# Two attentions over diagonals: order of outputs and spreads on TensorE, fillers, and who makes the products

## What was changed

In the third layer VectorE makes no products any more in units 2 and 3 (it made its own diagonal's and one pair's in each), and GpSimd makes all of them. TensorE's spread of the second half goes ahead of the outputs of the unit before, and 20 filler matmuls follow the scores of unit 1. In the second layer the first outputs of the unit before always stand between the two halves of the spread, the last ones follow the second half, scores of the unit after next come last, and 12 fillers stand behind the spreads of unit 0.

```diff
     def on_dve(u):
-        return 2 if u == 0 else 1
+        return (2, 1, 0, 0)[u]
+
+    def own_on_dve(u):
+        return u < 2
...
+    def own_product(eng, u):
+
+        return eng.tensor_tensor(prod[:, :, 0, :], q[:, :, SU * u:SU * (u + 1)], kp[:, :, PAD + SU * u:PAD + SU * (u + 1)], ALU.mult)
+
+    dve_products = [sum(own_on_dve(v) + on_dve(v) for v in range(u + 1)) for u in range(NU)]
+    pool_products = [sum(1 - own_on_dve(v) + npairs(v) - on_dve(v) for v in range(u + 1)) for u in range(NU)]
...
                     pool.wait_ge(g["scores"].sem, g["scores"].at(u))
+                if not own_on_dve(u):
+                    own_product(pool, u).then_inc(g["pool_products"].sem, 1)
                 for p in range(on_dve(u), npairs(u)):
                     products(pool, u, p).then_inc(g["pool_products"].sem, 1)
...
                 if u + 1 < NU:
                     score(u + 1)
                 if u:
+                    spread(u, 1)
                     out_start(u - 1)
-                    spread(u, 1)
                     out_end(u - 1)
+                else:
+                    keep_clock(c, pe, 20, bank=7)
...
                 if u + 1 < NU:
                     divide(u + 1)
-                if u + 2 < NU:
-                    multiply_own(u + 2)
-                    multiply_pairs(u + 2)
                 if u:
                     residual(u - 1)
...
@@ second layer, TensorE @@
                 spread(u, 0)
                 if u == 0:
                     score(1)
-                if u == NU - 1:
+                if u:
                     out_start(u - 1)
                 spread(u, 1)
+                if u:
+                    out_end(u - 1)
+                else:
+                    keep_clock(c, pe, 12, bank=7)
                 if u + 2 < NU:
                     score(u + 2)
-                if 0 < u < NU - 1:
-                    out_start(u - 1)
-                if u:
-                    out_end(u - 1)
             out_start(NU - 1)
             out_end(NU - 1)
```

More of the change, by code:

```diff
@@ L1805, in products @@
                                  windows(kp[:, :, at:at + SU], o), ALU.mult)
-    dve_products = [sum(1 + on_dve(v) for v in range(u + 1)) for u in range(NU)]
-    pool_products = [sum(npairs(v) - on_dve(v) for v in range(u + 1)) for u in range(NU)]
+    def own_product(eng, u):
+        return eng.tensor_tensor(prod[:, :, 0, :], q[:, :, SU * u:SU * (u + 1)], kp[:, :, PAD + SU * u:PAD + SU * (u + 1)], ALU.mult)
+    dve_products = [sum(own_on_dve(v) + on_dve(v) for v in range(u + 1)) for u in range(NU)]
+    pool_products = [sum(1 - own_on_dve(v) + npairs(v) - on_dve(v) for v in range(u + 1)) for u in range(NU)]
     weighted = [sum(2 * npairs(v) for v in range(u)) for u in range(NU + 1)]
@@ L1967, in multiply_own @@
                     dve.wait_ge(g["scores"].sem, g["scores"].at(u))
-                dve.tensor_tensor(prod[:, :, 0, :], q[:, :, SU * u:SU * (u + 1)], kp[:, :, PAD + SU * u:PAD + SU * (u + 1)],
-                                  ALU.mult).then_inc(g["dve_products"].sem, 1)
+                own_product(dve, u).then_inc(g["dve_products"].sem, 1)
             def multiply_pairs(u):
```

## The computation

```python
# third layer: every query sees itself and the keys 1, 2, 4, ..., 128 places before it
def fenwick_mask(T):
    m = np.zeros((T, T), dtype=bool)
    for i in range(T):
        j = i + 1
        while j <= T:
            m[i, j - 1] = True
            j += j & -j
        step = 1
        while i - step >= 0:
            m[i, i - step] = True
            step *= 2
    m &= np.tril(np.ones((T, T), dtype=bool))
    return jnp.asarray(m)
attn = jnp.einsum('bhtd,bhsd->bhts', q, k) * scale
attn = jnp.where(mask[None, None], attn, -jnp.inf)
attn = jax.nn.softmax(attn, axis=-1)
out = jnp.einsum('bhts,bhsd->bhtd', attn, v)
...
# second layer: the attended axis is the batch of 8
scores = jnp.einsum('ibhd,jbhd->ijbh', q, k) / np.sqrt(D_K)
```

## Baseline

| | |
|---|---|
| median of three runs | 1583.7 us |
| profiled execution, its own time | 1589.02 us |
| its span in the trace | 1587.3 us |
| TensorE matmul busy | 1422.1 us (90%) |
| VectorE busy | 1010.1 us (64%) |
| ScalarE busy | 815.8 us (51%) |
| GpSimd busy | 603.4 us (38%) |
| units of the second layer's attention | 663 to 718 us of the span |
| units of the third layer's attention | 846 to 925 us of the span |

### One profiled run, no edit

How to read it: one execution, slowest core, us unless ns; L and a number is a source line. 1 busy time by engine, 2 the same in 40 slices (tenths; PEclk the granted TensorE clock), 3 DMA queues, 4 the chain that set the end, 5 groups by cost and what they waited for, 6 DMA issues and landing times. The chain is left out here.

```text
span 1587.3 us, 30377 instructions
## 1 busy us (share of the span) xinstructions
PE 1422.1 (90%) x10625; PEld 692.3 (44%) x10680; DVE 1010.1 (64%) x2034; ACT 815.8 (51%) x1532; POOL 603.4 (38%) x767
## 2 busy tenths in 40 slices
PE   7988899999999999878987898999978799979997
PEld 5766623333354443435643452222244333433354
DVE  5777578888363221374556758999667677457736
ACT  4555537777633332404542044788854467446737
POOL 7112347878503567240034531101021355135521
PEclk8999969999999999978997798999996989898979
DMA  2000453211210000001000036321010531153100
GB/s 104 2 0 0 138 159 119 53 46 30 78 46 0 0 1 0 1 0 40 26 7 1 0 131 193 98 61 46 16 32 9 170 102 51 38 175 103 47 1 27
DMA packets 82521, 85.44 MB, mean 54 GB/s; under 512 B 7372, under 2 KB 68044, under 8 KB 81900
## 3 DMA queue, kind: packets, MB, share of 16 engines
q1 hardware_dynamic: 79160, 76.32, 15.7%
q10 hardware_dynamic: 3264, 7.87, 1.3%
HBM read 51.06 MB, written 32.51 MB: 53 GB/s over the span
## 5 line engine op out<-in xcount | busy, mean ns | idle before, releaser
L1528 ACT ACTIVATE arena<-ps 128x1024 f32<-128x1024 f32 x256 | 262.1, 1025 | 91.1 <-PE ps L1406 84.1
L1391 PE MATMUL ps<-k_stack,q_stack 49*128 49x512 bf16 x512 | 201.4, 403 | 17.9 <-issue 7.1
L1406 PE MATMUL ps<-q_stack,k_stack 51*128 51x256 bf16 x1024 | 198.7, 280 | 1.0 <-issue 0.5
L1543 DVE CUSTOM_DVE_ANT_0 small<-ps,mask_b 128x512 bf16<-128x512 f32 x256 | 171.2, 689 | 34.8 <-PE ps L1391 33.3
L1546 DVE TENSOR_REDUCE small<-ps 128x1 f32<-128x512 f32 x256 | 164.4, 686 | 15.7 <-PE ps L1391 10.3
L1430 PE MATMUL ps<-arena,v_pad 128*32 128x256 f32 x2048 | 163.4, 393 | 1.1 <-ACT arena L1528 1.1
L1709 ACT ACTIVATE arena<-ps 128x384 f32<-128x384 f32 x256 | 117.8, 488 | 78.9 <-PE ps L1634 78.2
L1732 DVE TENSOR_REDUCE small<-ps 128x6 f32<-128x768 f32 x128 | 120.7, 955 | 52.4 <-PE ps L1612 51.1
L1133 POOL TENSOR_SCALAR_AFFINE_SELECT arena<-arena 128x256 f32<-128x256 f32 x256 | 102.3, 407 | 124.4 <-ACT arena L1709 124.0
L2865 POOL TENSOR_TENSOR arena<-arena 128x512 f32<-128x512 f32 x64 | 79.7, 1266 | 94.0 <-ACT arena L2760 94.0
L2791 DVE TENSOR_TENSOR arena<-ps,arena 128x512 f32<-128x512 f32 x64 | 44.3, 691 | 102.4 <-PE ps L2708 102.3
(11 more groups left out here) (369 smaller groups left out, 3105.8 us busy)
## 6 DMA issues: line engine op xcount, KB each, us to landing
q_stack<-q_scratch SPq DMA_DIRECT2D x128, 96.0 KB
k_stack<-k_scratch SPq DMA_DIRECT2D x64, 192.0 KB
k_stack<-k_scratch SPq DMA_DIRECT2D x64, 96.0 KB
k_scratch<-arena SPq DMA_DIRECT2D x6, 768.0 KB, 3.6
arena<-in_ctxT SPq DMA_DIRECT2D x8, 512.0 KB, 6.3
k_scratch<-arena SPq DMA_DIRECT2D x14, 256.0 KB, 3.3
k_scratch<-arena SPq DMA_DIRECT2D x6, 512.0 KB, 4.5
arena<-in_ctxT SPq DMA_DIRECT2D x12, 256.0 KB, 3.0
```

The costliest lines, as they stand in the source:

```text
L1391: pe.matmul(ps[:, t, :], c.q_stack[par][64 * e:64 * e + ROW_MAX, pr, t * P:(t + 1) * P], c.k_stack[par][64 * e:64 * e + ROW_MAX, pr, :], s ...
L1406: mm = pe.matmul(ps[:, bank, (ch % 2) * S:(ch % 2 + 1) * S], c.k_stack[prv][64 * e:64 * e + ROWS, pr, ch * P:(ch + 1) * P], c.q_stack[prv] ...
L1528: act.activation(buf.probs[j % 8], ps[:, bank:bank + 2, :].rearrange("p a n -> p (a n)"), ACT.Exp, scale=scale).then_inc(g["probs"].sem, 1)
L1543: dve.tensor_tensor_reduce(buf.junk[t], ps[:, t, :], c.mask_b[:, M_X + t * SC:M_X + (t + 1) * SC], 1.0, FLOOR, op0=ALU.add, op1=ALU.max, a ...
```

## Expected

No engine was taken as full: in both stages VectorE, GpSimd and TensorE wait for each other in turn. Gains of 5.5 (third layer), 3.5 (second layer) and 0.5 (fillers) sum to 9.5 us, from 1583.7 to about 1574 us, range 1569 to 1579.5.

## Timing with the edit

The kernel needs nearly the same time, 0.46% less.

The changed kernel took 1574.07 us, the median of 20 runs (1557.52 to 1582.36); the kernel before took 1579.19 us in 20 runs beside them (1572.98 to 1589.56). The medians lie 5.1 us apart. The ratio is 0.9954, with a 95% interval from 0.9935 to 0.9972: 7.3 us less, between 4.4 and 10.3; it leaves out two slow executions of the changed kernel, those over 1.5% above its fastest. The 1583.7 us from which the prediction started was the median of only three runs, and 4.5 us above that of 20.

A forecast was written before the change was run, and what follows sets the result against it.

The forecast's parts named there:

- The spread ahead of the outputs, third layer: Third layer's attention: spread(u, 1) no longer behind the first outputs; outputs end 7 us earlier, 5.5 us taken as gain.
- Products on GpSimd "nearly free": Third layer, units 2 and 3: GpSimd makes VectorE's products too, done at 875.5, where scores(2) start anyway at 875.25.
- the weighing 3 to 4 us earlier: Third layer: with the products off VectorE, the weighing of each unit starts 3 to 4 us earlier.
- alone brings little: Third layer: the earlier weighing by itself gains little, as scores(2) don't move; no size given.
- GpSimd's five products: Third layer: three products took 7.47 us; with two more, one of half size, GpSimd needs about 11.2 us.
- Second layer, outputs moved into the wait behind the spread: Second layer's attention: outputs of 3.73 us move into the wait behind spread(1, 0); saves 3.7 us, 3.5 kept.
- as TensorE then idles about 3 us: Second layer: TensorE's idling ahead of spread(3, 0), the reason to keep 3.5 us of the 3.7 saved.
- Fillers, 0.5 us in all: Both stages: 20 and 12 matmuls fit into waits of 5.4 and 3.8 us, cost nothing, speed following spreads: 0.5 us.

The follow-up runs named there:

- The base: The kernel before the change, with each of the two attention stages run eight times in a row instead of once: 2902.12 us (2893.33 to 2906.96).

## Review

### Why the prediction was right in its total and wrong in some of its parts

**The main cause of the measured 7.3 us is the order on TensorE in the third layer's attention.** The second half of its spread (the matmuls that spread the probabilities over the head's rows) no longer stands behind the outputs of the unit before. Putting that order back, with everything else of the change kept and the stage run eight times in a row, made a pass of the stage 80.0 us long instead of 73.8: 6.2 us. The fillers come second: taking them out of the changed kernel cost 1.2 us a pass in the third layer and 1.5 in the second. Against this, the new order in the second layer costs 1.9 us a pass: 58.0 us with it and 56.1 without.

**The total: right, partly by luck.** Forecast were 1574 us, 1569 to 1579.5, and 9.5 us of gain; measured were 1574.07 us and 7.3 us (4.4 to 10.3). With each stage run eight times the change saved 73.2 us, 9.1 for each pair of passes (one of each stage). Two misses cancelled: the third layer's stage gave 8.6 us instead of 5.5, the second layer's 1.1 instead of 3.5. And the median met the forecast so closely because the starting point of 1583.7 us was the median of three runs; 20 runs gave 1579.19, from which 9.5 us less would have been 1569.7.

**The spread ahead of the outputs, third layer: right mechanism, sized too low.** Forecast were 5.5 us for order and products together; without the fillers a pass took 75.0 us instead of 82.4, 7.4 less. The forecast had the last outputs end 7 us earlier and took off 1.5 us because some of them would run at the lower clock. That is the term that was mis-sized. In all 24 passes with the new order TensorE waited at most 0.28 us ahead of the last unit's first spread, and from there to the end took 16.2 us at a granted clock of 1.00. In all 24 with the old order it waited 2.45 to 2.46 us there, and then took 18.8 or 20.5 us at 0.82 or 0.75. So the outputs do not only leave the path of the spread; they fill the wait, and the clock stays up behind it. Of the 6.2 us that the order is worth, 19.4 - 16.2 = 3.2 in the mean lie in this last stretch. The other rise of the clock that the two profiles show, from 0.67 to 1.00 around scores(2) (the third unit's), is not the order's: with the old order put back and the fillers kept it was 1.00 from the end of scores(1) to spread(2, 0) in all eight passes, and a pass still took 80.0 us.

**Products on GpSimd "nearly free", the weighing 3 to 4 us earlier, which "alone brings little": right, and it brought next to nothing.** One reading behind it was off: VectorE's products of unit 2 ran from 869.50 to 874.52, not once the spread was done but beside it (869.63 to 871.72). Forecast were 11.2 us for GpSimd's five products; they took 1.27 + 9.63 = 10.9. With the old order the weighing started 2.5 us earlier in unit 1 and 3.7 in unit 2, and the products were worth 0.7 us. With the new order and the products back on VectorE a pass took 73.2 us, no longer than the 73.8 of the changed kernel. Two things work against them. Scores now wait for GpSimd: they started 0.09 us after its last product. And in unit 1 VectorE's normalisation, on the path to the next spread, takes 2.29 us instead of 1.24. It ends 0.61 us after the GpSimd instruction that runs when it starts, in both cases. The Trainium skill, "SBUF — State Buffer", section "SBUF: two separate sides", says that a VectorE instruction with two operands in SBUF and a GpSimd instruction that reads SBUF take one pair of ports as an exclusive lock, each for the whole instruction. The traces agree: in all 150 normalisations of this size, in all eight traces, the end came 0.61 to 0.63 us after that of the GpSimd instruction running at the start, and they took from 0.76 to 2.29 us accordingly.

**Second layer, outputs moved into the wait behind the spread, 3.5 us: wrong.** The whole change saved 1.1 us a pass there, and the new order alone nothing: 59.5 us against 59.1 without fillers, and 58.0 against 56.1 with them, a loss. The step that failed is the one that priced the new wait ahead of the last unit's first spread at 0.2 us, "as TensorE then idles about 3 us". The wait was foreseen, 3.60 us in the traces, and its price was not. With the old order TensorE waited at most 0.21 us there, and the rest of the pass took 10.6 us at a clock of 1.00, in all 24 passes. Behind the wait it took 12.2 to 15.5 us at 0.86 to 0.67, in all 16. The Trainium skill, "TensorE: Matmul & The Clock Gate", section "HAM oscillation — how this bites in real kernels", describes how waits between groups of matmuls, there for a DMA, let the clock fall for the group behind them. The traces agree in part: behind the wait of 3.60 us ten output matmuls took 3.61 to 4.64 us in every pass of the changed kernel, but behind the wait of 2.03 us one unit earlier the same ten took 2.43 us in five passes and 3.81 to 4.63 in three. With 8 and 14 more fillers in the shorter and the longer of these waits, that spread came 2.0 us earlier in the mean, the rest took 11.8 us instead of 13.7, and the pass 54.1 instead of 58.0. So the outputs did leave the path, as forecast, and the clock took back what that gained.

**Fillers, 0.5 us in all: too low.** Alone they save 1.7 us in the third layer and 2.8 in the second, and the kernel of eight passes 39.3 us. On top of the rest of the change they are worth 2.4 us a pair of passes by the times. In the third layer the spread behind them took 1.14 us instead of 2.09, and the 16 matmuls of the own diagonal's spread after it 2.00 instead of 3.68, in every pass: 2.6 us in one place where 0.5 were forecast for both layers.

The profiles of before and after, one of each, would have misled: their spans differ by 19.3 us, of which 9.7 arose ahead of any changed instruction.

### What to carry to other kernels

Where TensorE works off a loop of waits, put first what another engine waits for (the spread), and behind it what only has to be done some time (the outputs); that was worth 6.2 us of an 80 us stage. Look where the moved work lands. In the third layer it filled a wait of 2.46 us, and the clock stayed up behind it; in the second it left a wait of 3.60 us, and the clock fell. Price the matmuls behind every new wait at both levels. Work taken off a busy engine gains nothing as long as what follows it waits for something else: here the next spread stood behind the scores and outputs. The kernel as changed isn't the best of those measured: with the second layer's new waits filled as well, a pass there took 54.1 us instead of 58.0.

### What the runs showed of the hardware

- The same code, the second layer's stage of the changed kernel, ran at clocks from 0.83 to 0.97 in passes that followed each other directly, and took from 61.9 to 54.3 us. Where the waits were filled it took 54.3 us seven times in eight.
- In the third layer the last stretch, with the same 56 matmuls, took 16.2 us at a clock of 1.00 behind a wait of at most 0.28 us, and 18.8 or 20.5 us at 0.82 or 0.75 behind one of 2.45 to 2.46 us, in 24 passes each.
- The base's third-layer stage fell into a strict alternation, 81.6 and 83.2 us, clock 0.79 and 0.77. Why is open.
- One VectorE instruction of 128x576 with both operands in SBUF took from 0.76 to 2.29 us, and ended 0.61 to 0.63 us after the GpSimd instruction that ran at its start, 150 times in 150.
